# Eight expert groups instead of seven inside the relations stage of a graph kernel

**Trace summary.** The page is one execution under the profiler, slowest core; times in us unless marked ns, Lnnn a source line. Parts: engine busy times, 40 slices in busy tenths (PEclk is TensorE's granted clock), DMA queues, the critical chain, the costliest instruction groups (busy, mean ns, idle before and its releaser), DMA issues. The chain is left out here.

```text
span 3014.5 us, 39170 instructions
## 1 busy us (share of the span) xinstructions
PE 2536.1 (84%) x9508; PEld 1702.9 (56%) x9508; DVE 1785.2 (59%) x4163; ACT 908.1 (30%) x1799; POOL 1973.8 (65%) x1892
## 2 busy tenths in 40 slices
PE   4616999999999999999999935999999999920497
PEld 3515666666666666665566513666666666620265
DVE  6866576665566666656750026456655555456688
ACT  2312333333343333333333312333333333300321
POOL 7377787776567777777720037777777777777255
PEclk9857999999999999999999977999999999955699
DMA  7473455554554565555531274455555555443331
GB/s 245 107 200 92 141 148 170 168 154 146 165 147 143 156 176 161 158 155 157 166 99 70 96 258 143 147 145 154 154 150 155 175 148 149 142 118 105 126 122 69
DMA packets 257283, 443.01 MB, mean 147 GB/s; under 512 B 51178, under 2 KB 148066, under 8 KB 257186
## 3 DMA queue, kind: packets, MB, share of 16 engines
q0 software_dynamic: 84608, 232.41, 29.2%
q1 hardware_dynamic: 136626, 176.53, 17.0%
q10 hardware_dynamic: 35952, 33.04, 3.2%
HBM read 275.36 MB, written 166.45 MB: 147 GB/s over the span
## 5 line engine op out<-in xcount | busy, mean ns | idle before, releaser
L828 POOL DMA_INDIRECT gat_rows<-h_table,idx x799 | 920.9, 1153 | 305.6 <-issue 240.3
L1460 POOL DMA_INDIRECT rel_rows<-transformed,rel_idx x799 | 757.4, 948 | 500.6 <-issue 484.9
L1072 PE MATMUL bank<-tr_wr,tr_xt 128*128 128x512 f32 x1568 | 717.5, 597 | 21.7 <-ACT tr_row L921 16.8
L1072 PEld LDWEIGHTS bank<-tr_wr,tr_xt 128*128 128x128 f32 x1568 | 294.3, 190 | 301.9 <-issue 268.0
L1037 PE MATMUL bank<-mo_xt,mo_w 128*128 128x256 f32 (+1 forms) x1600 | 415.3, 384 | 21.5 <-ACT mo_ht L912 19.1
L921 ACT ACTIVATE tr_row<-bank 128x512 f32<-128x512 f32 x392 | 233.8, 598 | 659.4 <-PE bank L1072 628.3
L1515 PE MATMUL bank<-ex_xt,ex_w 128*128 128x512 f32 x896 | 420.3, 596 | 9.4 <-ACT ex_ht L1591 7.9
L1656 DVE SCALAR_TENSOR_TENSOR bank<-rel_rows,rel_now,bank 128x256 f32<-128x256 f32 x823 | 403.1, 490 | 40.3
L1524 PE MATMUL bank<-ex_w,ex_ht 128*128 128x256 f32 x1792 | 420.5, 380 | 0.0
L1524 PEld LDWEIGHTS bank<-ex_w,ex_ht 128*128 128x128 f32 x1792 | 340.7, 190 | 129.8 <-issue 93.8
L1055 PE MATMUL bank<-mo_w,mo_ht 128*128 128x256 f32 x1568 | 370.2, 382 | 5.1 <-ACT mo_ht L912 5.1
(11 more groups left out here) (307 smaller groups left out, 2265.2 us busy)
## 6 DMA issues: line engine op xcount, KB each, us to landing
transformed<-tr_row SPq DMA_DIRECT2D x392, 256.0 KB, 2.3
ys<-ex_y ACTq DMA_DIRECT2D x224, 128.0 KB, 1.9
gat_rows<-h_table,idx POOLq DMA_INDIRECT x799
rel_rows<-transformed,rel_idx POOLq DMA_INDIRECT x799
ex_w<-L_ffn_W SPq DMA_DIRECT2D x16, 512.0 KB, 11.7
ff_ye<-ys SPq DMA_DIRECT2D x14, 512.0 KB, 8.3
h_table<-hrow SPq DMA_DIRECT2D x49, 132.0 KB, 2.8
records<-xa SPq DMA_DIRECT2D x49, 132.0 KB
```

Source lines behind the costliest of these rows:

```text
L828: pool.indirect_dma_start(out=rows[:, column(u, j), :], out_offset=None, in_=p.h_table[:], in_offset=bass.IndirectOffsetOnAxis(ap=idx[u][: ...
L1072: ins = pe.matmul(p.bank[6 + c % 2][:], xt2[:, k, u * P:(u + 1) * P], wr[:, k, m * CW:(m + 1) * CW], start=(k == 0), stop=(k == KD - 1))
L1460: pool.indirect_dma_start(out=rows[:, column(u, j), :], out_offset=None, in_=p.transformed[:], in_offset=bass.IndirectOffsetOnAxis(ap=idx[ ...
```

**Timings so far.**

| what | value |
|---|---|
| time, median of 3 (lowest to highest) | 3016.42 us (3014.91 to 3020.02) |
| profiled execution, its own time | 3016.27 us |
| its span in the profile | 3014.5 us |
| busy, share of the span: PE / DVE / ACT / POOL | 84% / 59% / 30% / 65% |
| gathers of `relations` (L1460) | 799, 948 ns each, first at 1772.9 us |
| last expert matmul of `relations` (L1524) starts | 2649.0 us |
| last weighted add of `relations` (L1656) starts | 2797.1 us |
| first result batch of `feed_forward` on VectorE (L2084) | 2836.5 us |
| last VectorE operation (L2110) starts | 3005.95 us |

**Reference program.**

```python
transformed = jnp.einsum('ni,rio->rno', h, weight)            # relations
msg = transformed[rel_type, src] * norm
x3 = x + jax.ops.segment_sum(msg, dst, num_segments=N)
xf = layernorm(x3)                                            # experts
logits = jnp.mean(xf, axis=nodes) @ Wr + br                   # one row: one choice for all
...                                                           # softmax, capacity, top 2: i0, i1 and w0, w1
h = gelu(einsum('nd,edf->enf', xf, W1) + b1)                  # 8 experts, 256 -> 512
y = einsum('enf,efd->end', h, W2) + b2                        # 512 -> 256
out = layernorm(w0 * y[i0] + w1 * y[i1] + xf) * gamma + beta + x3
```

**Change tried.** One more group of four tiles passes the eight experts in `relations`, so `DONE` goes from 28 to 32 and `TAIL` from 21 to 17. All else follows from these constants: `p.rec` has 32 slots instead of 28, the first load of it is 32 tiles instead of 28, and `feed_forward` has 8 done batches and 5 tail batches (the last of one tile), in the order D D D T D D T D D T D T T.

```diff
-G, GROUPS = 4, 7
+G, GROUPS = 4, 8
 DONE, TAIL = G * GROUPS, NT - G * GROUPS
```

**Predicted.** The prediction took GpSimd's gathers to set the relations stage and VectorE to fill the last stage. Its terms, +1 - 4.2 + 1.9 - 1.5, gave about -3 us, so 3013.5 us, range 3008 to 3019 us.

**Effect.** Run time stayed within half a per cent, down by 0.11%.

The changed kernel takes 3012.13 us (median of 40 runs, 3007.29 to 3015.51), the kernel before 3015.34 us (40 runs, 3012.16 to 3020.02). The ratio is 0.9989 with a 95% interval of 0.9984 to 0.9994, so it is 3.3 us faster, between 1.8 and 4.8 us.

What follows compares the result with a forecast made beforehand.

Steps and rivals of the forecast that it cites:

- the extra group hides in relations: Relations stage: eight experts for four tiles take idle TensorE 111 us, ending near 2762 us, about 35 us before the adds.
- The slowing of the gathers by 7%: Relations stage: result stores running on beside the gathers to 2762 us might slow them by 7% over 111 us, 8 us.
- The larger first load: Start of relations: the first load of tiles grows by 0.5 MB and may delay first add and gathers, about +1 us.
- The lost waits: Last stage: VectorE's waits of 1.13 and 3.03 us for the second tail batch's matmuls should go, -4.2 us.
- the forecast's way to a slower kernel: Relations and last stage: gathers slowed 8 us, extra done batch waiting 3 us for loads, 3024 us; slower by over 0.2%: 0.10.
- The dearer done batch: Last stage, VectorE: a done batch has two passes of 1.67 us, a tail batch one of 1.41 us, +1.9 us.
- GpSimd's smaller share: Last stage: GpSimd has four small adds fewer and disturbs VectorE less, 1 to 2 us, entered as -1.5 us.
- What the forecast took from TensorE: Last stage: one tail batch becoming a done batch takes 27.8 us and a few transposes from TensorE, mostly off the path.

**Why the prediction was right.**

**The main cause.** The change makes the kernel 3.3 us faster (ratio 0.9989, interval 0.9984 to 0.9994) and not 27 us, because VectorE, not TensorE, fills the last stage, in which the kernel finishes the expert results and writes the output. The change takes 26.7 us of work from TensorE there, and only the few microseconds in which VectorE waited for the matmuls could come out of it: that wait fell from 7.4 to 1.8 us, and TensorE's wait for VectorE rose from 1.7 to 24.9 us. Three runs bear it out. With half of the second matmul of the tail batches left out of the kernel before, TensorE did 31.7 us less there and the time fell by only 6.3 us. With one group fewer instead of one more, VectorE waited 40.7 us for the matmuls and the time rose by 29.5 us. With 32 bias additions of GpSimd left out of the changed kernel, VectorE's same 446 operations took 139.03 instead of 151.88 us and the time fell by 11.8 us, though TensorE's work there did not fall (125.31 and 126.90 us).

**That the extra group hides in relations: right.** The step was that TensorE is idle at the end of the stage of the gathers and takes the extra group there. Eight experts for four tiles were priced at 111 us, from the matmuls of the tail batches alone, and the last expert matmul moved by 117.8 us (by 113.7 and 113.9 us in two other runs with eight groups); the end was put near 2762 us, and its start is at 2766.8 us, 27 us ahead of the last weighted add. GpSimd issues 41 gathers in 50 us with and without experts beside it. With the extra group in relations and the last stage left as before the time was 1.0001 of before (0.9992 to 1.0010). The slowing of the gathers by 7%, feared as the way to a slower kernel, did not come.

**The larger first load, put at +1 us: of the right order at the start, not seen at the end.** The first operation of the first tile (L1661) started 13.9 us after the last setup operation before and 16.4 us after the change, so 2.5 us later. The gathers between 1770 and 1800 us waited 1.9 us in the kernel after, 1.8 and 1.9 us in the two other runs with 32 tiles in the load, and 0.3 us in the kernel before and in the two other runs with fewer tiles in it: 1.5 to 1.6 us more. But from the first gather to the last it takes 1011.3 to 1012.4 us in the three runs with the larger load and 1011.0 to 1012.8 us in the three without, so its effect on the time could not be told from scatter.

**The lost waits, put at -4.2 us: right in place, the size a little off.** The step was that VectorE would no longer wait for the matmuls of the second tail batch, which now comes behind one more done batch. Its two waits, 1.13 and 3.03 us, are gone. The wait of the first tail batch also fell, from 3.03 to 1.80 us, and the waits for GpSimd's additions behind the loads from `ys` rose from 2.7 to 3.5 us, where the forecast's way to a slower kernel feared 3 us. In all VectorE waits 4.8 us less. A part of that may be scatter: with the last stage left as before, one execution had 4.7 us of waits for the matmuls where the profiled one of the kernel before had 7.4 us.

**The dearer done batch, put at +1.9 us, and GpSimd's smaller share, put at -1.5 us: both mis-sized, and the sum came out as -1.3 instead of +0.4 us of VectorE's busy time.** A done batch has two combining passes over its four tiles and a tail batch one, and undisturbed they still take 1.67, 1.67 and 1.41 us. But the three groups of combining operations together (L2084, L2092 and L2088) went from 38.0 to 41.3 us, 3.3 us more, since passes that run beside GpSimd's additions take up to 3.44 us. All other operations of VectorE in the stage together took 4.6 us less, 3.4 us of it in the root steps, with the same number of operations. GpSimd has only 66 additions in place of 70, so it matters more what they fall on. In the chain of 13 dependent root steps a step takes 0.65 us beside an addition and 0.16 us without, so 8 steps that meet additions cost about 4 us more. These differences are from one execution of each kernel, and how much of them is scatter is not shown. The Trainium skill states, in "SBUF — State Buffer", section "Who interferes with whom", that GpSimd and VectorE's second port are one shared pair, held for a whole instruction, and that VectorE instructions with two inputs in SBUF contend for it with GpSimd instructions that read SBUF, as do VectorE instructions in a two-port mode. The trace agrees: VectorE's steps fall into GpSimd's pace of 0.68 us.

**The sum.** Forecast was 1 - 4.2 + 1.9 - 1.5, about -3 us, and -3.3 us was measured. Stage by stage the last stage is 6.1 us shorter in the profiled pair and 4.0 us shorter against the run that had the relations part alone (175.9 to 171.9 us); the start of relations may take back up to 1.6 us of it. That brings 2.4 to 6.1 us, and the measured interval of 1.8 to 4.8 us fits the lower part. Terms of 1 us each can't be settled from one trace a kernel, and that so many small terms met the measurement so closely is partly luck: the first load's +1 us could not be seen, and the two terms of VectorE's busy time were off by 1.7 us together.

**What the forecast took from TensorE.** It was put at 27.8 us and a few transposes, and 26.7 us of busy time went. A tail batch takes 14.00 + 13.83 us of matmuls and 0.89 us of transposes at full clock, but the matmuls left at the end became slower: the mean granted clock was 0.71 from 2950 us to the end of the kernel after (0.90 in the kernel before), and 64 matmuls that came behind 13.1 us of waiting took 15.50 instead of 13.8 us. It did not reach the time, since TensorE then waited for VectorE again.

**What to carry to other kernels.**

- When work is moved away from a stage, price it on the engine that the stage still waits for. TensorE's 26.7 us were worth 3.3 us, since VectorE waited only 10 us in the stage (7.4 us for the matmuls, 2.7 us for GpSimd); read who waits for whom at the point where the two meet (here the evacuation of the PSUM banks), and take those waits as the most that can be won as long as VectorE's own work stays the same. The chain that ended last does not give that: in the kernel before it ran through 86.6 us of TensorE's matmuls.
- A balance between two engines is a kink: one group fewer cost 29.5 us, one more gave 3.3 us. The slope on one side says nothing of the other.
- After such a step look at the engine that now sets the pace, and at who disturbs it: 32 additions on GpSimd, for whose ends VectorE waited only 3.5 us, cost 11.8 us in all.

**What was not expected of the hardware.**

A VectorE operation on 128x4 elements, 0.16 us long by itself, took 0.65 us beside GpSimd's additions on 128x256 elements, about four times as long, while a 1.67 us pass over 128x256 elements took at most 3.44 us, so that a chain of dependent small operations suffers most. With 32 of these additions taken away, the same 446 operations of VectorE took 139.03 instead of 151.88 us. And the gathers of GpSimd were not touched by a further group of TensorE work and result stores beside them, some 114 us: 41 in 37.81 us at 105 and at 145 GB/s.
